# A segment sort on one core: GpSimd's spread one supertile later, flags after the places, records taken out last, two more one-hots on ScalarE

## The edit

On VectorE the release of the spread (`l_rdy`) moves from behind the making of `OHL` into the following supertile, ahead of the product at L629. The next supertile's flags are made between `OHL` and the one-hots; taking out the records of the supertile before moves to the end; 12 of the 26 one-hots stay with VectorE and 14 go to ScalarE, which now squares and rectifies in place in `DH`. TensorE's order becomes place, then the ranks of the supertile after the next one. Another wait stands behind `STEP`.

```diff
@@ -387,8 +387,7 @@
         stage = [take(NW * L * REC) for _ in range(2)]
         stage4 = [z.rearrange("p (w l c) -> p w l c", l=L, c=REC) for z in stage]
         ix = [take(NW, I32) for _ in range(2)]
-        ACTD = 12
-        apart = [[take(WS // 2, BF16) for _ in range(ACTD)] for _ in range(2)]
+        ACTD = 14
         iota_w = take(WS // 2, BF16)
         crow = take(NW * CH * L // 2, BF16)
         crow4 = crow.rearrange("p (w c l) -> p w c l", c=CH, l=L)
@@ -626,6 +625,8 @@
                                             RT[b][:, 0:256].rearrange("p (g c) -> p g c", g=2)[:, :, 0:NC], ALU.add))
                     go(v.tensor_tensor(gpos[1 - b], gpos[b], n_all, ALU.add))
                     need(a2)
+                    if not first:
+                        v.sem_inc(l_rdy, 1)
                     n = go(v.tensor_tensor(prod.rearrange("p (g j c) -> p g j c", g=2, j=GJ),
                                            B[b].rearrange("p (g j c) -> p g j c", g=2, j=GJ),
                                            A2.unsqueeze(2).to_broadcast([P, 2, GJ, NC]), ALU.mult))
@@ -643,24 +644,24 @@
                     need(lf)
                     need(go(v.tensor_tensor(OHL[b], iota_b[:, 0:L].unsqueeze(1).to_broadcast([P, J, L]),
                                             l_f.unsqueeze(2).to_broadcast([P, J, L]), ALU.is_equal)))
-                    v.sem_inc(l_rdy, 1)
+                    if not last:
+                        flags(1 - b, s + 1)
                     for j in range(J - ACTD):
                         n = go(v.tensor_scalar(DH[b][:, j * WS:(j + 1) * WS], iota_w, seg_f[b][:, j:j + 1], None, ALU.is_equal))
-                    if not first:
-                        take_out(1 - b)
                     need(n)
                     v.sem_inc(d_rdy, 1)
                     if not last:
-                        flags(1 - b, s + 1)
                         before(1 - b, s + 1)
                         attributes(1 - b)
                     need(go(v.tensor_tensor(ANC[:, 1:NC + 1], gpos[b], INC[:, 0:NC], ALU.subtract)))
-                    go(v.tensor_tensor(STEP, ANC[:, 1:NC + 2], ANC[:, 0:NC + 1], ALU.subtract))
+                    need(go(v.tensor_tensor(STEP, ANC[:, 1:NC + 2], ANC[:, 0:NC + 1], ALU.subtract)))
                     need(go(v.tensor_tensor(hit3, INC.unsqueeze(1).to_broadcast([P, NW, NC + 1]),
                                             g8.unsqueeze(2).to_broadcast([P, NW, NC + 1]), ALU.is_le)))
                     need(go(v.tensor_tensor(hit3, hit3, STEP.unsqueeze(1).to_broadcast([P, NW, NC + 1]), ALU.mult)))
                     need(go(v.tensor_reduce(dsum, hit3, AX, ALU.add)))
                     go(v.tensor_tensor(dest[b], dsum, g8, ALU.add))
+                    if not first:
+                        take_out(1 - b)
                     settle()
 
                 for b in range(2):
@@ -712,11 +714,11 @@
                     m.then_inc(y_rdy, 1)
 
                 ranks(0)
+                ranks(1)
                 with t.Fori(0, NS // 2 - 1) as i:
                     for b in range(2):
-                        ranks(1 - b)
                         place(b)
-                ranks(1)
+                        ranks(b)
                 place(0)
                 place(1)
 
@@ -736,11 +738,13 @@
                     consume(a, da_free[b])
                     for n in range(ACTD):
                         j = J - ACTD + n
-                        a.activation(apart[b][n], iota_w, ACT.Square, scale=-1.0, bias=seg_f[b][:, j:j + 1]).then_inc(s_sq, 1)
+                        a.activation(DH[b][:, j * WS:(j + 1) * WS], iota_w, ACT.Square, scale=-1.0,
+                                     bias=seg_f[b][:, j:j + 1]).then_inc(s_sq, 1)
                     for n in range(ACTD):
                         j = J - ACTD + n
                         a.wait_ge(s_sq, n + 1)
-                        last = a.activation(DH[b][:, j * WS:(j + 1) * WS], apart[b][n], ACT.Relu, scale=-1.0, bias=1.0)
+                        o = DH[b][:, j * WS:(j + 1) * WS]
+                        last = a.activation(o, o, ACT.Relu, scale=-1.0, bias=1.0)
                     last.then_inc(da_rdy, 1)
                     a.sem_inc(s_sq, -ACTD)
                 with a.Fori(0, NS // 2) as i:
```

## The computation

```python
edge_index = jnp.stack([src, dst])
h = relu(layernorm(x));  x = x + gnn0(h, edge_index, weight)        # attention sums over the edges of a node
h = relu(layernorm(x));  x = x + gnn1(h, edge_index, edge_attr)     # messages, segment_sum over src
...
e_rowsum = jax.ops.segment_sum(edge_e, edge[0], num_segments=N)
h_prime = jax.ops.segment_sum(edge_e[:, None] * h_e[edge[1]], edge[0], num_segments=N)
...
x = jnp.concatenate([h[src], h[dst], edge_attr], axis=-1)
aggr = jax.ops.segment_sum(msg, src, num_segments=N)
```

## Baseline

| | before |
|---|---|
| time, median of 3 | 16106.59 us (16105.65 to 16107.97) |
| the profiled execution's own time | 16099.68 us |
| its span | 16098.0 us |
| VectorE busy | 9425.0 us (59%) |
| GpSimd busy | 9587.4 us (60%) |
| TensorE matmuls busy | 6140.6 us (38%) |
| ScalarE busy | 3877.8 us (24%) |

### One profiled run, no edit

How to read it: one execution, slowest core, us unless ns; L and a number is a source line. 1 busy time by engine, 2 the same in 40 slices (tenths; PEclk the granted TensorE clock), 3 DMA queues, 4 the chain that set the end, 5 groups by cost and what they waited for, 6 DMA issues and landing times. The chain is left out here.

```text
span 16098.0 us, 194993 instructions
## 1 busy us (share of the span) xinstructions
PE 6140.6 (38%) x49674; PEld 4904.2 (30%) x49675; DVE 9425.0 (59%) x18516; ACT 3877.8 (24%) x7442; POOL 9587.4 (60%) x9968
## 2 busy tenths in 40 slices
PE   0134343333111111111115963333333333378996
PEld 0133333333111111011104862222222222126995
DVE  4899999999433433433426883444444444357774
ACT  1444545454000000000005960000000000044333
POOL 0144444444577777777774745777777777704772
PEclk6566666666555555555557986666666666689998
DMA  2000000000344344444454432333333333474331
GB/s 60 3 6 7 6 7 6 7 7 7 74 88 88 86 88 88 88 88 88 86 77 99 151 95 64 80 81 81 81 81 81 81 81 81 72 210 143 106 106 50
DMA packets 1142328, 1160.53 MB, mean 72 GB/s; under 512 B 688770, under 2 KB 832770, under 8 KB 1142019
## 3 DMA queue, kind: packets, MB, share of 16 engines
q1 hardware_dynamic: 845634, 680.39, 15.6%
q0 software_dynamic: 235008, 248.13, 10.3%
q10 hardware_dynamic: 61632, 231.44, 3.8%
HBM read 872.56 MB, written 286.75 MB: 72 GB/s over the span
## 5 line engine op out<-in xcount | busy, mean ns | idle before, releaser
L1519 POOL DMA_INDIRECT big<-b_d,big x3424 | 3271.1, 955 | 1349.9 <-issue 995.4
L1044 POOL DMA_INDIRECT big<-h_d,big x3424 | 3277.7, 957 | 1140.9 <-issue 988.8
L1086 PE MATMUL ps<-big 128*128 x3424 | 736.7, 373 | 3755.1 <-PEq L143 3755.0
L1598 PE MATMUL ps<-big 128*128 x3424 | 596.0, 330 | 2884.3 <-PEq L143 2884.3
L1086 PEld LDWEIGHTS ps<-big 128*128 128x128 bf16 x3424 | 441.2, 161 | 4050.4 <-issue 4047.5
L1598 PEld LDWEIGHTS ps<-big 128*128 128x128 bf16 x3424 | 433.0, 158 | 3230.8 <-issue 3230.8
L1845 POOL TENSOR_SCALAR big<-iota_f,big 128x128 f32<-128x128 f32 x1498 | 874.4, 604 | 851.6 <-DMA big<-rec_d 532.4
L739 ACT ACTIVATE big<-big 128x512 bf16<-128x512 bf16 x1488 | 924.3, 708 | 1849.3 <-ACTq L143 1849.3
L1639 DVE TENSOR_TENSOR big<-ps,big 128x1024 f32<-128x1024 f32 x214 | 262.1, 1225 | 1595.5 <-DVEq L143 1595.5
L785 POOL DMA_INDIRECT rec_d<-big x496 | 752.5, 1517 | 720.4 <-POOLq L143 574.5
L770 POOL TENSOR_TENSOR big<-HA,big 128x624 bf16<-128x624 bf16 x124 | 162.8, 1313 | 1662.1 <-POOLq L143 1662.1
(11 more groups left out here) (400 smaller groups left out, 16715.0 us busy)
## 6 DMA issues: line engine op xcount, KB each, us to landing
big<-e_d SPq DMA_DIRECT2D x428, 512.0 KB, 3.2
rows_d<-big ACTq DMA_DIRECT2D x214, 544.0 KB, 2.8
big<-rows_d SPq DMA_DIRECT2D x214, 544.0 KB, 3.4
HA<-slots_d SPq DMA_DIRECT2D x214, 512.0 KB
big<-slots_d SPq DMA_DIRECT2D x214, 512.0 KB
e_d<-big ACTq DMA_DIRECT2D x214, 512.0 KB
big<-rec_d SPq DMA_DIRECT2D x860, 64.0 KB, 3.0
big<-h_d,big POOLq DMA_INDIRECT x3424
```

Source lines behind the costliest of these rows:

```text
L1044: gp.indirect_dma_start(G[g][:, t * ROW:(t + 1) * ROW], None, h0_d, bass.IndirectOffsetOnAxis(idx[g % 2][:, t:t + 1], 0)).then_inc(gath[g] ...
L1086: m = t.matmul(XS[q % 2][:, n, 0:3 * D + 3], OT3[g % 2][:, o, :], T0[:, ds(chunks[o // 2] * TW, 3 * D + 3)], start=True, stop=True)
L1519: gp.indirect_dma_start(G[g][:, t * D:(t + 1) * D], None, b_d, bass.IndirectOffsetOnAxis(idx[g % 2][:, t:t + 1], 0)).then_inc(gath[g], 16)
L1598: m = t.matmul(XST[q % 2][:, n // 2, n % 2, :], OT3[g % 2][:, o, :], T1[:, ds(chunks[o // 2] * (3 * D), 3 * D)], start=True, stop=True)
```

## Measured

| | before | after |
|---|---|---|
| time, median | 16106.12 us (16098.55 to 16112.78, 8 runs) | 15553.39 us (15544.64 to 15559.73, 8 runs) |
| the profiled execution's own time | 16099.68 us | 15539.04 us |
| its span | 16098.0 us | 15537.3 us |
| VectorE busy | 9425.0 us (59%) | 8841.5 us (57%) |
| GpSimd busy | 9587.4 us (60%) | 9601.3 us (62%) |

A forecast was written before the change was run, and what follows sets the result against it. VectorE was taken to bound the sort: minus 6.0, plus 0.6, 0.3 and 0.1, stated as net about 5.2 us a supertile, 124 times: 645 us, less 20 for filling and draining. Predicted 15,480 us, range 15,380 to 15,680.

The forecast's parts named there:

- VectorE bounds the sort: In the sort, VectorE sets the pace: 27.7 us a supertile, idle for about 1 us of each.
- the stall is GpSimd's: GpSimd's spread (1.31 + 4.44 us) blocks VectorE's one-hots, 8.89 us for 14; the longest takes 4,482 ns.
- the multiply with one operand in PSUM and the reduction with one operand would not be held by the spread: At L629 and L633 on VectorE, 2.83 us for the reduction and about as much before it, neither held.
- The strongest way to the other side: Multiply and reduction held by the spread as the one-hots were, the wait only moving: 16,110 us; within 0.2% had 0.03.
- the 12 one-hots left then take 2.9 us instead of 8.9: VectorE's one-hots, freed of the spread and two fewer: minus 6.0 us a supertile.
- 0.3 us more for the scatter: The scatter's index DMAs now meet VectorE's one-hots: plus 0.3 us a supertile.
- The pace of 0.24 us: Time for each one-hot once GpSimd is silent, from 11 passing in 2.60 us.
- The addition behind the reduction: At L634, the spread outlasts the reduction and the addition reads two SBUF operands: plus 0.6 us a supertile.
- Waits: Extra waits in each supertile: plus 0.1 us.
- The sum: Net gain of about 5.2 us a supertile, 124 times: 645 us.
- filling and draining: At the ends of the sort, the longer pipeline gives back 20 us of the gain.
- nothing else becomes the limit: ScalarE's 28 operations take 16.1 us, TensorE's parts 10.2, the new ring about 19, below the new 22.5 a supertile.

## Looking back

### Why the prediction was right, and which terms were off

The main cause of the outcome, 553 us: GpSimd's two multiplies (the spread) no longer run beside VectorE's one-hots, and the new order keeps the later spread from making VectorE wait. Before, one one-hot in each supertile took as long as the longer multiply, 4.4 us, and another lost about 1 us to the shorter one. With only the release of the spread put back in the changed kernel, it took 16050.76 us against 16077.83 for the kernel before on the same chip: 27 of some 551 us were left. With the longer multiply left out of the old kernel it took 15585.38 us, 492 us less.

- That VectorE bounds the sort, and that the stall is GpSimd's: right. From the first product to the last a supertile went from 27.6 to 23.1 us, and the sort ends 549 us earlier.
- That the multiply with one operand in PSUM and the reduction with one operand would not be held by the spread: right, 2.84 and 2.83 us with it beside them, 2.83 and 2.83 without. The strongest way to the other side, that the wait would only move onto these two, did not happen. The Trainium skill says as much ("SBUF — State Buffer", section "Who interferes with whom"): a VectorE instruction with at most one SBUF input outside the two-port modes does not contend with GpSimd, while two-port modes, which `tensor_scalar` may enter, do, and the one that starts first keeps the shared ports for its whole instruction. These traces agree, with 2.84 us for the product and 4,482 ns for the blocked one-hot; which mode a one-hot ran in no run here shows.
- The term that was mis-sized: "the 12 one-hots left then take 2.9 us instead of 8.9", with 0.3 us more for the scatter, 3.2 in all. From first start to the next operation they take 4.04 us. The pace of 0.24 us was read from a stretch in which 11 instructions show busy time, but that count includes one already running when the stretch begins; undisturbed, 12 take 3.24 us (measured with the scatter held back), 0.26 us from start to start. The scatter costs 0.64 us, since three of its four indirect DMAs stretch a one-hot by about 0.2 us each. And 0.16 us pass between the last one-hot and the next operation, the counts' first, where before the taking out began 0.08 us ahead of the last one-hot's end; the prediction had no term for this.
- The addition behind the reduction: forecast plus 0.6 us, measured 0.29 instead of 0.19 us. The spread took 5.62 us instead of 5.75, and started early enough to end just with the reduction.
- Waits: forecast plus 0.1 us; about 0.15. The gap ahead of the flags fell from 0.48 to 0.18 us, those around the end of the supertile rose from 0.50 to 0.95 us (24.9/95 + 65.7/95).
- The sum: the prediction's own terms (6.0 less 0.6, 0.3 and 0.1) leave 5.0 us a supertile, or 620 us, and not the 5.2 and 645 with which it went on, a slip of 25 us. Measured, 8.81 to 4.04 us is 4.8 less, and 0.25 back for the addition and the waits leaves 4.5 us. Over the 123 steps from the first product to the last the traces show 552 us; the end of the longer pipeline gives back about 2 (from the last product to the last taking out 31.7 instead of 29.8 us), where 20 for filling and draining were allowed. So the sort ends 549 us earlier, and 553 is measured. That the pipeline cost less than allowed made up for a part of the two misses, by luck.
- Where the 4.8 us come from, as an estimate from the undisturbed pace: 14 one-hots would have taken 3.76 us undisturbed, so the spread cost 5.1 of the 8.89 us, and two one-hots fewer are worth 0.5; the scatter takes 0.64 of this back, and the gap behind the last one-hot 0.24.
- That nothing else becomes the limit: right. ScalarE's 28 operations take 16.0 us (2011.90 to 2027.86). TensorE is done with the ranks at 2022.5 us, and VectorE reads them at 2026.9, so the 0.9 us that VectorE is idle just before is not spent on waiting for them; what it is spent on is not shown.

What the prediction did not ask is whether the release alone would do. It would not: moved alone in the old kernel it left 16053.29 us against 16101.82, because VectorE then waited 4.1 us a supertile for TensorE ahead of taking the records out. Which parts of the new order are needed, beside taking the records out last, stays open. Two one-hots more on ScalarE are worth 98 us of the 553, by ratio (0.9718 with 12, 0.9657 with 14).

### What to carry to other kernels

A train of equal instructions with one outlier as long as an operation of another engine beside it points to a collision; leave that operation out once to see. Then look for work on the bounding engine that the other one can lie under, and move it there. Moving it makes its result late, so move what consumes the result as far back as well, or the stall can return as a wait. Take the cost of an undisturbed train from starts of single instructions, not from a count in a window cut through it.

### What the runs showed of the hardware

- An indirect DMA of GpSimd can also hold VectorE, though briefly: the one-hot that was running when it ended took about 550 instead of 345 ns, a cast 0.44 instead of 0.20 us. Not every one does: with the release alone moved, the first of the four stretched no one-hot, and why stays open.
- The other way round, the flags (a `tensor_tensor` with two SBUF inputs, 2.84 us) held an indirect DMA until they were done: 3.57 us instead of 0.96. The section of the Trainium skill named above ("SBUF — State Buffer", "Who interferes with whom") has a VectorE instruction with two inputs in SBUF contend with a GpSimd instruction that reads SBUF, and infers that `tensor_tensor` does not stall the making of descriptors. The indirect DMA also reads its list of destinations from SBUF, so the wait fits the first; no run here shows which part of it waited.
- TensorE meets its place first now, after 12.5 us idle, at the lower of its two levels (1.2 GHz), and is at the higher (2.4 GHz) further on. Three stretches of the changed kernel (VectorE's busy time at L650, granted clock, DMA share, GB/s):

```profile
2015.30:2015.70 0.40, 0.38 (x2) 0.50 0.00 0
...
2015.70:2016.40 0.70, 0.70 (x3) 0.89 0.00 0
2016.40:2017.35 0.95, 0.95 (x5) 1.00 0.12 35
```

The first 26 matmuls of the place took 2.81 us, the last 1.53; the ranks, now behind it, took 0.77 us for 13 where they took 1.24 before. From first to last the two parts need 10.8 us instead of 10.2: it is mainly the part that pays for the lower clock that changed, and little the sum.
